# Cross-attention scores split into two 64-row halves of the matmul array, and a new order inside each step

## The chip, the cores and the metric

The kernel runs on one Trainium2 chip, on all 8 of its cores; each core works on 4 of the 32 batches and the cores don't talk to each other. The metric is the device time of the slowest core, in microseconds (us). TensorE (PE in the rows; PEld is its weight load) does matmuls, VectorE (DVE) and ScalarE (ACT) read their results, GpSimd (POOL) does small elementwise work, and SyncE (SP) issues most of the DMAs.

## The reference

One decoder layer with layer norms after each block: self-attention, cross-attention to a context of 1444 tokens, and a gated feed-forward block. Cut to what matters here:

```python
x = rmsnorm(x) * ln_w
q = (x @ wq.T).reshape(B, 100, 32, 16)            # 32 query heads
k = (ctx @ wk.T).reshape(B, 1444, 8, 16)          # 8 key heads, each shared by 4 query heads
v = (ctx @ wv.T).reshape(B, 1444, 8, 16)
scores = einsum("bqhd,bkhd->bhqk", q, repeat(k, 4)) / 4
attn = softmax(scores)                            # in float32
out = einsum("bhqk,bkhd->bqhd", attn, repeat(v, 4)) @ wo.T
```

## The kernel before

The program has three stages on every core. `encode` does the self-attention of the 4 batches and projects the context to keys and values. `attend` does the cross-attention. The feed-forward block ends it. A block boundary, at which all engines meet, lies between `encode` and `attend`.

Keys and queries are float32 numbers split in a high and a low part. A stack of 48 rows (`STACK`: three terms of 16 features) lets one matmul add high times high, high times low and low times high. Two key heads ("groups") stand on top of each other in a tile of 128 rows: rows 0 to 47 hold group 0, rows 48 to 95 group 1, and rows 96 and 97 of the query tile hold the high and low part of minus the row's maximum, against ones in the key tile. The query tile is block diagonal: its 800 columns (`COLS`) are 400 queries of group 0, with zeros in the rows of group 1, and 400 of group 1.

`attend` goes through 8 parts (`PARTS`: 4 batches, 2 halves of the key heads), each of 12 key tiles (`KT`) of some 120 tokens, so 96 steps. I number the parts h = 0 to 7 and the steps of a part k = 0 to 11. A step has these pieces, and each engine runs its share of them in program order:

- `scores(s, 0)` and `scores(s, 1)` (line 1731): for each of 2 pairs of key heads, two matmuls give the transposed scores with the maximum already subtracted, one per group, into two PSUM banks. A pair waits until ScalarE has read that pair's scores of the step before.
- ScalarE takes the exponential of a pair (line 1830, 120x800).
- `values(s - 1)` (line 1745): 4 matmuls in column groups of 32, each in two passes, weigh the values with the exponentials of the step before.
- Maxima of a later part: 38 per part (`MAXIMA`), each one matmul of 128 queries by 480 keys (line 120) into one of 3 PSUM banks (`MX`) and one VectorE reduction (line 1861) that frees the bank. Two of the 38 hold the left-over queries ("rest", line 125, three matmuls). They run ahead of the part that needs them by `LEAD` = 5 steps, 3 or 4 in a step, and 4 or 5 in a step in the first 7 steps.
- After the 38th maximum of a part, `turn_maxima` turns them from columns to rows, VectorE splits them in high and low, and SP writes them into the query tile with 6 DMAs (lines 105 and 106).
- At k = 1 the outputs of the part before are turned (`out`); in an even part after the first, the steps k = 2, 4, 6 and 7 (`AFTER`) turn the attended tokens (`o_turned`), project them (`proj`, 12 matmuls), normalize (`norm`) and turn the result (`x2_turned`). Each of these but `norm` takes a turn in the ring of 3 banks as well. VectorE splits what was turned into a high part (line 1915) and a low part (line 1917).
- ScalarE also squares feed-forward weights (line 1844), about one tile every 1.9 steps up to step 85. From these a flag is worked out, which goes through DRAM and for which TensorE waits after the last step.

The order on TensorE in a step comes from `step_work`, which gives four lists:

```python
now = [("max", n) for n in taken(s)]
parts = [now[0:1], now[1:2], now[2:3], now[3:]]
```

TensorE does `scores(s, 0)`, lists 0 and 1, `scores(s, 1)`, list 2, `values(s - 1)`, list 3.

`encode` computes the 38 maxima of the first part itself, one at a time between the matmuls of the context, and its last work is to have SP write the first maxima rows.

Of the kernel before, what the change touches and what calls it, by code (L numbers as in the profile page):

```python
# [23 lines left out]
KV = 8  # L24
# [3 lines left out]
P = 128  # L28
# [27 lines left out]
COLS = 2 * REP * SEQ  # L56
FULL, REST = divmod(COLS, P)
PER_PAIR = FULL * UNITS + 1
MAXIMA = PAIRS * PER_PAIR
# [3 lines left out]
MROW_DMAS = 2 * (PAIRS + 1)  # L63
KST_DMAS = 2 * TERMS
QST_DMAS = 2 * TERMS + TERMS
# [12 lines left out]
def load_key_stacks(queue, keys, kparts, part, loaded):  # L78

    for group in range(2):  # L80
        for r, kind in enumerate((0, 0, 1)):
            at = STACK * group + HD * r
# [4 lines left out]
def load_query_stacks(queue, queries, rest_queries, qparts, b, loaded):  # L87

    for group in range(2):
        for r, kind in enumerate((0, 1, 0)):  # L90
            at = STACK * group + HD * r
            src = qparts[kind, b].rearrange("a (g d i) t -> g d a (i t)", g=2, i=REP)[group]
            cols = slice(group * REP * SEQ, (group + 1) * REP * SEQ)
            queue.dma_start(queries[at:at + HD, :, cols].bitcast(F32), src).then_inc(loaded, 16)
            if group == 1:
                rest = rest_queries[at:at + HD, :, (UNITS - 1) * REST:UNITS * REST].bitcast(F32)
                queue.dma_start(rest, src[:, :, REP * SEQ - REST:REP * SEQ]).then_inc(loaded, 16)


def load_maxima_rows(queue, queries, part, high, low, loaded):  # L100

    for r, (rows, rest) in enumerate((high, low)):
        to = queries[2 * STACK + r:2 * STACK + r + 1, part * PAIRS:(part + 1) * PAIRS, :].bitcast(F32)
        for a in range(PAIRS):
            queue.dma_start(to[:, a, 0:FULL * P], rows[a * FULL:(a + 1) * FULL, :].bitcast(F32)).then_inc(loaded, 16)
        queue.dma_start(to[:, :, FULL * P:COLS], rest[:, :].bitcast(F32)).then_inc(loaded, 16)


def maximum(n):

    h, rest = divmod(n, MAXIMA)
    pair, rest = divmod(rest, PER_PAIR)
    tile, unit = divmod(rest, UNITS)
    return h, pair, tile, unit


def scores_to_reduce(nc, out, queries, rest_queries, keys, tile, unit):

    if tile < FULL:
        return nc.tensor.matmul(out[:, 0:UN[unit]], queries[:, tile * P:(tile + 1) * P], keys[:, U0[unit]:U0[unit] + UN[unit]],  # L120
                                start=True, stop=True)

# [161 lines left out]
def encode(nc, x, xT, ctxT, wqkv, bqk, bv, wout, bout, wqT, lnw, wkvT, head_mask, stage, xT_f, bv_b, bqk_b, mask, prob, xT_h, xT_l, w_h, w_l, xb,  # L284
           vaug, kst0, kst1, qst0, qrest0, mrow_h, mrow_l, mrest_h, mrest_l, kst1_in, kst1_ones, mrow_in, x1_out, qparts, kparts):
# [1849 lines left out]
```

## Time and profile before

| | |
|---|---|
| median of 3 runs | 571.05 us (570.79 to 572.41) |
| time of the profiled execution | 572.19 us |
| its span on the slowest core (core 0) | 570.4 us |
| spans of all cores | 565.7 to 570.4 us |
| mean granted TensorE clock, of full speed | 0.972 to 0.979 |
| busy share of TensorE, VectorE, ScalarE, GpSimd | 90%, 59%, 51%, 26% |

A matmul's busy time runs from its first column to its modelled end, and matmuls overlap, so a busy TensorE need not be one at its peak. Times in rows are from the start of the span.

### The profile page before, as it was taken

The page shows a single profiled execution, that of the slowest core. Times are in us where ns is not written, and L with a number is a line of the kernel's source. Part 1 is how long each engine was busy: PE and PEld are TensorE (multiplying, and loading weights), DVE is VectorE, ACT ScalarE, POOL GpSimd, SP SyncE. Part 2 cuts the span into 40 slices and gives each one's busy share as a digit, 9 for nine tenths or more (in the row PEclk, how much of TensorE's full clock was granted, in tenths as well). Part 3 has the DMA queues.
Part 4 walks back from the last instruction along what each step waited for, and adds up shares of the span by engine and source line. Part 5 has one row for each costly group of instructions (what it writes and reads, how often), then busy time and mean ns, then how long its engine had stood idle before and what let it go on. Part 6 is the DMA issues. An engine that isn't in the chain of part 4 may idle for free.

```text
span 570.4 us, 8806 instructions; the slowest of 8 cores (565.7 to 570.4 us)
## 1 busy us (share of the span) xinstructions
PE 514.2 (90%) x3209; PEld 350.9 (62%) x3209; DVE 336.5 (59%) x605; ACT 290.4 (51%) x470; POOL 147.2 (26%) x176
## 2 busy tenths in 40 slices
PE   4979888798898866999999999999999998999992
PEld 4857666577666645555556555555556443898881
DVE  3743364443476672897777878878787500533346
ACT  4302555435344120458776677767777697422222
POOL 1411958866565427111001001010000000000003
PEclk9989999799998996999999999999999999999997
DMA  8771564574762616946448182662611140222201
GB/s 233 180 222 35 155 181 124 153 144 110 120 205 85 106 56 127 94 116 120 90 85 133 57 128 60 119 116 67 121 57 56 39 123 0 78 72 56 55 2 60
DMA packets 35080, 59.02 MB, mean 103 GB/s; under 512 B 9929, under 2 KB 20874, under 8 KB 35034
## 3 DMA queue, kind: packets, MB, share of 16 engines
q1 hardware_dynamic: 29418, 48.18, 39.2%
q10 hardware_dynamic: 5616, 10.23, 6.6%
q8 instruction: 28, 0.46, 0.4%
q14 instruction: 18, 0.15, 0.1%
HBM read 49.10 MB, written 9.19 MB: 102 GB/s over the span
## 4 chain that ended last, share of the span: by engine, by line
PE 51%; DVE 4%; DMA 3%; issue 1%; ACT 1%; POOL 0%; ACTq 0%; DVEq 0%; POOLq 0%
PE c_ps_st L1731 12%; PE c_ps_pv L1745 11%; PE c_ps_mx L120 10%; DMA low_scratch<-c_size_col 3%; PE f_ps_u L1201 2%; PE f_ps_y L1221 2%; PE f_ps_u L1202 2%; PE f_ps_y L1224 2%; PE f_ps_g L1202 2%; PE f_ps_g L1201 2%; PE c_ps_mx L125 2%; PE c_ps_mx L72 1%; PE c_ps_mx L74 1%; DVE c_pmax L1861 1%; PE c_ps_mx L73 1%
## 5 line engine op out<-in xcount | busy, mean ns | idle before, releaser
L1830 ACT ACTIVATE c_prob<-c_ps_st 120x800 f32<-120x800 f32 (+1 forms) x192 | 156.6, 838 | 80.5 <-PE c_ps_st L1731 77.0
L1861 DVE TENSOR_REDUCE c_pmax<-c_ps_mx 128x1 f32<-128x480 f32 (+1 forms) x252 | 150.7, 651 | 33.2 <-PE c_ps_mx L120 32.7
L1745 PE MATMUL c_ps_pv<-c_prob,vaug 120*17 120x400 f32 (+1 forms) x768 | 83.2, 505 | 2.3 <-issue 2.3
L981 POOL TENSOR_TENSOR e_cx_l<-e_cx_f,e_cx_h 128x480 fp32r<-128x480 f32 (+1 forms) x48 | 61.2, 1284 | 26.8 <-ACT e_cx_h L752 25.8
L1731 PE MATMUL c_ps_st<-c_qst,kst 128*120 128x400 f32 (+1 forms) x144 | 40.8, 374 | 0.2
L1731 PE MATMUL c_ps_st<-qst,kst 128*120 128x400 f32 (+1 forms) x144 | 40.5, 362 | 0.0
L1731 PEld LDWEIGHTS c_ps_st<-c_qst,kst 128*120 128x120 f32 (+1 forms) x144 | 22.4, 182 | 26.5 <-issue 12.6
L1989 POOL CAST gate_h<-c_stage 128x512 fp32r<-128x512 int32 x12 | 7.3, 612 | 117.8 <-DMA c_stage<-gate 117.8
L120 PE MATMUL c_ps_mx<-kst,c_qst 96*128 96x480 f32 (+3 forms) x108 | 37.5, 399 | 0.1
L1731 PEld LDWEIGHTS c_ps_st<-qst,kst 128*120 128x120 f32 (+1 forms) x144 | 24.2, 182 | 18.0 <-issue 15.3
L752 ACT CAST e_cx_h<-e_cx_f 128x480 fp32r<-128x480 f32 (+1 forms) x36 | 21.4, 599 | 26.0 <-PE e_ps_v L634 26.0
L1285 ACT ACTIVATE f_act_g<-f_ps_g,f_gs 128x400 f32<-128x400 f32 (+2 forms) x17 | 9.1, 536 | 46.0 <-PE f_ps_g L1202 45.9
L1745 PEld LDWEIGHTS c_ps_pv<-c_prob,vaug 120*17 120x17 f32 (+1 forms) x768 | 12.8, 95 | 30.0 <-issue 17.1
L1312 DVE SCALAR_TENSOR_TENSOR f_hid<-f_ps_u,f_us,f_act_g 128x400 f32<-128x400 f32 (+2 forms) x17 | 9.5, 560 | 34.0 <-PE f_ps_u L1202 34.0
L936 DVE TENSOR_REDUCE e_pmax<-e_ps_x 128x1 f32<-128x480 f32 (+1 forms) x36 | 22.8, 654 | 8.3 <-PE e_ps_x L120 8.0
L120 PE MATMUL c_ps_mx<-kst,qst 128*128 128x480 f32 (+3 forms) x72 | 26.4, 411 | 0.7 <-DVE x2T_l L1875 0.3
L1844 ACT ACTIVATE c_squares<-c_stage 128x512 f32<-128x512 int32 x42 | 26.3, 625 | 0.0
L632 PE MATMUL e_ps_k<-e_cx_h,e_wkv_h 128*128 128x480 f32 (+1 forms) x48 | 22.5, 469 | 3.2 <-ACT e_vT L762 3.0
L120 PEld LDWEIGHTS c_ps_mx<-kst,c_qst 96*128 96x128 f32 (+1 forms) x108 | 20.1, 188 | 6.9 <-DVE c_pmax L1861 3.3
L826 DVE TENSOR_REDUCE e_smax<-e_ps_s 100x8 f32<-100x800 f32 x16 | 15.8, 986 | 13.0 <-PE e_ps_s L596 13.0
L72 PE MATMUL e_ps_x<-e_xT_h,e_w_h 128*128 128x400 f32 (+1 forms) x48 | 16.9, 352 | 6.0 <-DVE e_w_l L815 4.7
L1221 PE MATMUL f_ps_y<-f_down_h,f_hid_h 128*100 128x512 f32 x56 | 22.2, 396 | 0.0
(223 smaller groups left out, 1073.0 us busy)
## 6 DMA issues: line engine op xcount, KB each, us to landing
e_cx_f<-ctxT SPq DMA_DIRECT2D x32, 240.0 KB, 4.2
kst<-kparts_scratch SPq DMA_DIRECT2D x36, 180.5 KB, 6.4
e_cx_f<-ctxT SPq DMA_DIRECT2D x16, 242.0 KB, 3.9
f_stage<-down SPq DMA_DIRECT2D x14, 256.0 KB, 2.9
c_stage<-gate ACTq DMA_DIRECT2D x13, 256.0 KB, 3.2
c_stage<-up ACTq DMA_DIRECT2D x13, 256.0 KB, 2.9
c_stage<-down ACTq DMA_DIRECT2D x13, 256.0 KB, 2.9
e_stage<-wqkv SPq DMA_DIRECT2D x6, 512.0 KB, 5.9
```

The source lines that it names most:

```text
L72: nc.tensor.matmul(out, ah, bh, start=first and n == 0, stop=False)
L120: return nc.tensor.matmul(out[:, 0:UN[unit]], queries[:, tile * P:(tile + 1) * P], keys[:, U0[unit]:U0[unit] + UN[unit]], start=True, stop ...
L936: nc.vector.reduce_max(pmax[:, pair, tile, unit:unit + 1], scores[:, 0:UN[unit]], AX.X).then_inc(x_read[ring.bank(s)], 1)
L981: nc.gpsimd.tensor_tensor(cx_l[:, n % CX, 0:w], cx_f[:, n % CF, 0:w], cx_h[:, n % CX, 0:w].bitcast(F32), ALU.subtract).then_inc(cx_split, 1)
L1201: nc.tensor.matmul(out, w_high[:, cols], x2T_h[:, c, tokens], start=c == 0, stop=False)
L1202: done = nc.tensor.matmul(out, w_high[:, cols], x2T_l[:, c, tokens], start=False, stop=not low and c == CH - 1)
L1221: nc.tensor.matmul(out, hid_h[:, j % HOLD, tokens], w_high, start=opens, stop=False)
L1731: done = nc.tensor.matmul(ps_st[0:KTN[k], pair, group, 0:REP * SEQ], kst[h % SLOTS][:, pair, K0[k]:K0[k] + KTN[k]], qst[h // HALVES % QB][ ...
L1745: done = nc.tensor.matmul(ps_pv[32 * c:32 * c + VW, 0:REP * SEQ], vaug[0:KTN[k], b, k, GROUPS * part + c, :], prob[0:KTN[k], s % 2, c, :], ...
L1830: nc.scalar.activation(prob[0:KTN[k], s % 2, 2 * pair:2 * pair + 2, :], ps_st[0:KTN[k], pair, :, 0:REP * SEQ], ACT.Exp).then_inc(exp_done[ ...
L1844: nc.scalar.activation(squares[:, :], stage[:, i % STAGES, :], ACT.Square, accum_out=size[:, i - CH:i - CH + 1]).then_inc(squared, 1)
L1861: nc.vector.reduce_max(out, scores, AX.X).then_inc(mx_read, 1)
```

## The change

The two groups now stand at rows 0 and 64 (`ROW`), each with its 48 feature rows and, right below, its two rows for the maximum. The query tile holds 400 columns instead of 800 and no zeros. A scores matmul uses 50 rows of one half, a maximum 48 rows of one half, and neighbours in program order use different halves. The left-over queries stay in full-height matmuls.

In a step, both pairs' scores now come first, then whatever else stands in the third list and all maxima, then the values. `LEAD` is 6, and the first 12 steps take 4 maxima each (the very first 5). The two rest maxima of a part stand at its end. `turn` stays between the two pairs' scores.

The high part of what `o_turned` and `x2_turned` turn is copied by ScalarE, after both exponentials of that step, except for the last batch. The left-over queries are copied by ScalarE inside the chip (`copy_rest_queries`) instead of loaded by 3 DMAs. The maxima are split in high and low before they are turned, by two small VectorE instructions, and one copy after it takes the place of a copy and a subtraction. The maxima rows are written by 8 DMAs instead of 6. The key tile of slot 2 is set to ones at full height, and its load waits for that; the query tile is no longer zeroed.

In `encode` the maxima use a block-diagonal copy of the queries (`qdiag`) and matmuls of full height as before; it is loaded ahead of the split query tile, with 12 DMAs for both instead of 9.

```diff
+ROW = 64
+COLS = REP * SEQ
-PER_PAIR = FULL * UNITS + 1
-MAXIMA = PAIRS * PER_PAIR
+PER_PAIR = FULL * UNITS
+MAXIMA = PAIRS * (PER_PAIR + 1)
-MROW_DMAS = 2 * (PAIRS + 1)
+MROW_DMAS = 2 * 2 * 2
...
+def copy_rest_queries(nc, queries, rest_queries, copied):
+
+    for group in range(2):
+        rows = slice(ROW * group, ROW * group + STACK)
+        first = (UNITS - 1) * REST + group * GROUP_REST
+        nc.scalar.copy(rest_queries[rows, :, first:first + GROUP_REST], queries[rows, :, GROUP_FULL * P:COLS].bitcast(F32)
+                              ).then_inc(copied, 1)
...
     if tile < FULL:
-        return nc.tensor.matmul(out[:, 0:UN[unit]], queries[:, tile * P:(tile + 1) * P], keys[:, U0[unit]:U0[unit] + UN[unit]],
+        group, tile = divmod(tile, GROUP_FULL)
+        rows = slice(ROW * group, ROW * group + STACK)
+        return nc.tensor.matmul(out[:, 0:UN[unit]], queries[rows, tile * P:(tile + 1) * P], keys[rows, U0[unit]:U0[unit] + UN[unit]],
                                 start=True, stop=True)
...
-                    load_query_stacks(nc.sync, qst0, qrest0, qparts, 0, qst0_in)
+                    load_diagonal_stacks(nc.sync, qdiag, qparts, qdiag_in)
+                    load_query_stacks(nc.sync, qst0, qparts, 0, qst0_in)
...
-        LEAD = 5
+        LEAD = 6
...
-            if s < KT - LEAD:
-                return MAXIMA + AHEAD + max(0, -(-(s + 1) * (MAXIMA - AHEAD) // (KT - LEAD)))
+            if s < KT:
+                return MAXIMA + AHEAD + max(0, -(-(s + 1) * ((KT + LEAD) * MAXIMA // KT - AHEAD) // KT))
...
-            parts = [now[0:1], now[1:2], now[2:3], now[3:]]
+            parts = [[], [], now, []]
...
                 for group in range(2):
-                    done = nc.tensor.matmul(ps_st[0:KTN[k], pair, group, 0:REP * SEQ], kst[h % SLOTS][:, pair, K0[k]:K0[k] + KTN[k]],
-                                            qst[h // HALVES % QB][:, h % HALVES * PAIRS + pair, group * REP * SEQ:(group + 1) * REP * SEQ],
-                                            start=True, stop=True)
+                    rows = slice(ROW * group, ROW * group + STACK + 2)
+                    done = nc.tensor.matmul(ps_st[0:KTN[k], pair, group, 0:COLS], kst[h % SLOTS][rows, pair, K0[k]:K0[k] + KTN[k]],
+                                            qst[h // HALVES % QB][rows, h % HALVES * PAIRS + pair, :], start=True, stop=True)
...
+            def turned_high(step, full, high_done, high):
+                kind, b = step
+                act.wait_ge(full, b + 1)
+                nc.scalar.copy(high, ps_mx[:, bank_of(step), 0:CH * SEQ].rearrange("p (c q) -> p c q", c=CH)).then_inc(high_done, 1)
...
                 if k == 0 and h > 0:
                     read_output(h - 1)
+                if k == 0 and h % HALVES == 1 and h // HALVES + 1 < BATCH:
+                    rest_queries(h // HALVES + 1)
+                for kind, at in step_work(s)[2]:
+                    if kind in ("o_turned", "x2_turned"):
+                        highs[kind](at)
...
-                    nc.vector.tensor_reduce(nmax[:, :].rearrange("p (a t) -> p a t", a=PAIRS), pmax[:, h % 2], AX.X, ALU.max,
-                                            negate=True).then_inc(nmax_done, 1)
+                    nc.vector.tensor_reduce(nmax[:, :], pmax[:, h % 2], AX.X, ALU.max, negate=True).then_inc(nmax_done, 1)
+                    dve.wait_ge(nmax_done, h)
+                    nc.vector.tensor_copy(nsplit[:, :, 0, :], nmax[:, :].rearrange("p (g t) -> p g t", t=GROUP_FULL)).then_inc(nhigh_done, 1)
+                    dve.wait_ge(nhigh_done, h)
+                    nc.vector.tensor_tensor(nsplit[:, :, 1, :], nmax[:, :].rearrange("p (g t) -> p g t", t=GROUP_FULL),
+                                            nsplit[:, :, 0, :].bitcast(F32), ALU.subtract).then_inc(nsplit_done, 1)
...
-                dve.wait_ge(full, b + 1)
-                nc.vector.tensor_copy(high, turned).then_inc(high_done, 1)
+                if b == BATCH - 1:
+                    dve.wait_ge(full, b + 1)
+                    nc.vector.tensor_copy(high, turned).then_inc(high_done, 1)
                 dve.wait_ge(high_done, b + 1)
                 nc.vector.tensor_tensor(low, turned, high.bitcast(F32), ALU.subtract).then_inc(mx_read, 1)
...
-                nc.gpsimd.memset(kst[slot][2 * STACK:P].bitcast(F32), 1.0).then_inc(k_ones[slot], 1)
+                nc.gpsimd.memset(kst[slot][:, :, :].bitcast(F32), 1.0).then_inc(k_ones[slot], 1)
```

## Rows read from the trace of the kernel before

**Rows 1.** Busy time in stretches: parts h = 0, 3, 4 and 6 (span, engines, clock, DMA).

```profile
232.00:265.40 33.40, 32.95 (x190) 18.42 (x191) 29.36 (x55) 21.68 (x31) 4.24 (x6) 1.00 0.64 100
...
331.50:362.40 30.90, 30.90 (x194) 17.57 (x193) 24.41 (x46) 24.38 (x40) 2.45 (x4) 1.00 0.49 95
362.40:397.70 35.30, 35.11 (x213) 20.33 (x212) 28.27 (x54) 23.87 (x38) 3.15 (x6) 1.00 0.55 103
...
428.60:459.90 31.30, 31.22 (x197) 16.96 (x195) 18.92 (x38) 23.02 (x37) 0.74 (x2) 1.00 0.22 68
```

**Rows 2.** Chain that ended last, in order of time: start, us on the chain, what.

```profile
307.96 0.23 PE c_ps_mx L72
...
315.65 0.66 PE c_ps_mx L125 x3
...
321.89 0.49 PE c_ps_mx L120
...
326.16 0.56 PE c_ps_st L1731 x2
326.72 0.44 PE c_ps_mx L120 x2
327.15 0.36 PE c_ps_st L1731 x2
327.52 0.22 PE c_ps_mx L120
327.73 0.80 PE c_ps_pv L1745 x8
```

**Rows 3.** Timeline around a plain step of part 3: start us, us, engine, instruction.

```profile
356.95 0.63 PE L1731 MATMUL c_ps_st<-c_qst,kst 128*120 128x400 f32 x2
...
357.61 1.64 ACT L1830 ACTIVATE c_prob<-c_ps_st 120x800 f32<-120x800 f32 x2 [0.73 <-PE c_ps_st L1731]
...
357.83 1.79 DVE L1861 TENSOR_REDUCE c_pmax<-c_ps_mx 128x1 f32<-128x480 f32 x3 [0.58 <-PE c_ps_mx L120]
```

**Rows 4.** ScalarE in part 4, by line: busy us, mean ns of one | idle before.

```profile
L1830 ACT ACTIVATE c_prob<-c_ps_st 120x800 f32<-120x800 f32 (+1 forms) x25 | 20.6, 838 | 10.9 <-PE c_ps_st L1731 10.4
L1844 ACT ACTIVATE c_squares<-c_stage 128x512 f32<-128x512 int32 x6 | 3.7, 622 | 0.0
L1844 ACT ACTIVATION_READ_ACCUMULATOR c_squares<-c_stage 128x1 f32 x6 | 1.2, 193 | 0.0
L1822 ACT COPY c_oT<-c_ps_pv 128x400 f32<-128x400 f32 x1 | 0.5, 493 | 0.7 <-PE c_ps_pv L1745 0.7
```

**Rows 5.** VectorE in part 4, by line: busy us, mean ns of one | idle before.

```profile
L1861 DVE TENSOR_REDUCE c_pmax<-c_ps_mx 128x1 f32<-128x480 f32 (+1 forms) x36 | 21.6, 652 | 4.6 <-PE c_ps_mx L120 4.5
...
L1933 DVE TENSOR_TENSOR x<-c_ps_mx,c_x 100x512 f32<-100x512 f32 x1 | 0.7, 692 | 2.1 <-PE c_ps_mx L74 2.1
L1917 DVE TENSOR_TENSOR c_oT_l<-c_ps_mx,c_oT_h 128x400 fp32r<-128x400 f32 x1 | 0.6, 575 | 0.0
...
L1906 DVE TENSOR_TENSOR c_otok<-c_ps_mx,c_rsum 100x256 f32<-100x256 f32 x1 | 0.4, 424 | 0.0
L1890 DVE TENSOR_TENSOR c_mrow_l<-c_ps_mx,c_mrow_h 12x128 fp32r<-12x128 f32 x1 | 0.3, 279 | 0.1
```

**Rows 6.** Line 596, self-attention's 32-row scores, around 115 us: duration min/median/max, starts.

```profile
L596 PE MATMUL e_ps_s<-e_kdiag,e_qT x16: 327/328/408, 115.0 to 115.6; 32*100 32x200 f32 x16
```

**Rows 7.** Timeline at the boundary from `encode` to `attend`: SP's queue, TensorE, GpSimd.

```profile
212.22 1.56 SPq L105 DMA_DIRECT2D qst<-mrow_h  x2
...
218.13 0.69 PE L1787 MATMUL c_ps_pv<-qrest 1*128 1x400 f32 x1 [5.61 <-POOL c_eps L1972]
218.13 2.50 POOL L1975 MEMSET c_kst<- 32x2888 f32 x1
```

**Rows 8.** Busy time in a stretch after that boundary, with the granted clock (0.50).

```profile
220.00:223.00 3.00, 2.93 (x11) 2.25 (x10) 0.81 (x2) 0.00 (x0) 2.94 (x3) 0.50 0.81 202
```

**Rows 9.** VectorE's timeline near the end of `attend`.

```profile
482.89 0.27 DVE L1953 TENSOR_REDUCE c_size_most<-c_size_row 1x1 f32<-1x128 f32 x1 [18.11 <-DMA c_size_row<-low_scratch]
```

More of the change, by code:

```diff
@@ L109, in maximum, with load_diagonal_stacks @@
-def maximum(n):
[L111 to L114, printed above, removed]
+            queue.dma_start(queries[at:at + HD, :, :].bitcast(F32), src).then_inc(loaded, 16)
+def load_diagonal_stacks(queue, queries, qparts, loaded):
+    for group in range(2):
+        for r, kind in enumerate((0, 1, 0)):
+            at = ROW * group + HD * r
+            src = qparts[kind, 0].rearrange("a (g d i) t -> g d a (i t)", g=2, i=REP)[group]
+            queue.dma_start(queries[at:at + HD, :, group, :].bitcast(F32), src[:, 0:PAIRS]).then_inc(loaded, 16)
@@ new lines, in copy_rest_queries, with load_maxima_rows @@
+def copy_rest_queries(nc, queries, rest_queries, copied):
+    for group in range(2):
+        rows = slice(ROW * group, ROW * group + STACK)
+        first = (UNITS - 1) * REST + group * GROUP_REST
+        nc.scalar.copy(rest_queries[rows, :, first:first + GROUP_REST], queries[rows, :, GROUP_FULL * P:COLS].bitcast(F32)
+                              ).then_inc(copied, 1)
+def load_maxima_rows(queue, queries, part, rows, rest, loaded):
+    for group in range(2):
+        at = ROW * group + STACK
+        to = queries[at:at + 2, part * PAIRS:(part + 1) * PAIRS, :].bitcast(F32)
+        for a in range(PAIRS):
+            first = (group * PAIRS + a) * 2 * GROUP_FULL
+            queue.dma_start(to[:, a, 0:GROUP_FULL * P], rows[first:first + 2 * GROUP_FULL, :].bitcast(F32)).then_inc(loaded, 16)
+            queue.dma_start(to[:, a, GROUP_FULL * P:COLS], rest[a:a + 1, :, group * GROUP_REST:(group + 1) * GROUP_REST].bitcast(F32)
+                            ).then_inc(loaded, 16)
@@ L806, in _ @@
                     nc.scalar.mul(q0_h[:, at[0], :], ps_x[:, ring.bank(s), 0:SEQ], SCALE).then_inc(q0_high, 1)
+                elif step == "max" and at[0] == MAXIMA // 2:
+                    act.wait_ge(qst0_ready, 2)
+                    act.wait_ge(qst0_in, 16 * QST_DMAS)
+                    copy_rest_queries(nc, qst0, qrest0, qrest0_copied)
         @block.vector
@@ L935, in _ @@
                     if tile < FULL:
-                        nc.vector.reduce_max(pmax[:, pair, tile, unit:unit + 1], scores[:, 0:UN[unit]], AX.X).then_inc(x_read[ring.bank(s)], 1)
+                        nc.vector.reduce_max(pmax[:, column(pair, tile), unit:unit + 1], scores[:, 0:UN[unit]], AX.X).then_inc(x_read[ring.bank(s)], 1)
                     else:
@@ L1699, in take_maximum @@
                     pe.wait_ge(k_ones[h], 1)
-                rows = slice(0, P if b < QB else 2 * STACK)
+                if n % MAXIMA == PAIRS * PER_PAIR and b > 0:
+                    pe.wait_ge(qrest_copied, 2 * b)
                 at = part * PAIRS + pair
-                scores_to_reduce(nc, ps_mx[:, bank, :], qst[b % QB][rows, at, :], qrest[b % QB][rows, at, :], kst[h % SLOTS][rows, pair, :],
+                scores_to_reduce(nc, ps_mx[:, bank, :], qst[b % QB][:, at, :], qrest[b % QB][:, at, :], kst[h % SLOTS][:, pair, :],
                                  tile, unit).then_inc(mx_full, 1)
@@ L1857, in take_maximum @@
                 if tile < FULL:
-                    out, scores = pmax[:, h % 2, pair, tile, unit:unit + 1], ps_mx[:, bank, 0:UN[unit]]
+                    out, scores = pmax[:, h % 2, column(pair, tile), unit:unit + 1], ps_mx[:, bank, 0:UN[unit]]
                 else:
```

148 lines of the change are left out of this document (91 added, 57 removed).

## The prediction

> **What bounds the kernel now.** I read the busy time by stretches first, cut at the first exponential of each part of `attend`. Part 0 lasts 33.4 us, the odd parts 30.9, the even parts 2 and 4 with their projection 35.3, part 6 31.3; in part 3 TensorE is busy for all of its 30.90 us, VectorE for 24.41 and ScalarE for 24.38 [rows 1]. The reader is to see that TensorE sets the pace there, and that the two engines behind it have only a fifth to spare. The chain of waits confirms it: in a plain step it never leaves TensorE, and the step is 0.56 + 0.44 + 0.36 + 0.22 + 0.80 = 2.38 us [rows 2]. The first scores pair costs 0.20 more than the second; that is the switch away from the column groups of the values. The timeline of such a step shows what TensorE's results have to wait for: two exponentials take 1.64 us and three reductions 1.79 [rows 3]. So TensorE can be made faster than 2.38 by some 0.3 to 0.6 a step before these two take over, and what counts is whether the new order lets it run ahead of them.
>
> **What halves do to a plain step.** Whether two halves overlap can be read from self-attention's scores: 16 matmul records of 328 ns, each on 32 rows, all start within 0.6 us [rows 6], so four run side by side. I take two neighbours in different halves as one. From the end of the values before: first scores pair 0.38 (0.56 less half of 0.36), second pair 0.18, two maxima together 0.22, a third 0.22, values 0.80 [rows 2]: 1.80 us. ScalarE needs 1.64 [rows 3] plus a square of (3.7 + 1.2) / 6 = 0.82 [rows 4] every 1.9 steps, 2.07 on average. A plain step becomes 2.07, a gain of 0.31, and 1.80 right after a long step, where ScalarE has caught up.
>
> **What the order does to the other steps.** All maxima now stand before the values in a ring of three banks. A fourth use of the ring in a step waits until VectorE has read the first, and the values, the next scores and the next exponentials wait behind it. Times below count from the end of the values before.
>
> Four maxima: the first is written at 0.78, read 0.04 + 0.65 later [rows 5]; the fourth then takes 0.05 + 0.49, the price on the chain of a maximum that waited for VectorE [rows 2], and the values 0.80: 2.81 us. That holds at k = 0 and 6 in parts 1 to 5 and in nearly every step of part 0.
>
> k = 0 with k = 1: those values end at 2.81, ScalarE then copies the output (0.49 [rows 4]), its four transposes take some 0.6, VectorE reads them in 0.70 (0.42 [rows 5] and a reciprocal, which I put at 0.28, the largest of its small instructions [rows 5]), and only then the third maximum (0.54) and the values can follow: 6.1 us for both.
>
> k = 5 has both rest maxima: 0.38 + 0.18 + 0.22 + 2 x 0.66 [rows 2] + a switch + 0.80 = 3.0. k = 6 has `turn` between the scores pairs. It waits for the last rest reduction and three small instructions on VectorE, at most 0.28 each [rows 5], two of them new; with a fourth maximum behind the ring I get 4.1, in even parts with the normalization 4.8.
>
> `o_turned` at k = 2: the exponentials end at 0.42 + 1.64 = 2.06, ScalarE's copy at 2.6 (0.49, taken from its output copy of the same 128x400 [rows 4]), VectorE's low part at 3.2 (0.575 [rows 5]). VectorE, in order, can't reduce a maximum until then, and the third maximum needs this very bank: 3.2 + 0.54 + 0.80 = 4.55 us. `x2_turned` at k = 7 is the same, 4.5. Leaving the high part on VectorE would free the bank about 1 us earlier.
>
> `proj` at k = 4: 12 matmuls of 0.23 [rows 2] after 0.68, the residual 0.69 [rows 5], the third maximum, the values: 5.55; the step behind it, 3.1, since VectorE does the statistics first.
>
> **The sum.** Odd part: 6.1 + 3.0 + 4.1 + 6 x 2.07 + 2 x 1.8 = 29.2 against 30.9 [rows 1], three times -1.7. Parts 2 and 4: 6.1 + 4.55 + 1.8 + 5.55 + 3.1 + 4.8 + 4.5 + 1.8 + 3 x 2.07 = 38.4 against 35.3, twice +3.1. Part 6: its first six steps are those of an even part, 21.1; the others have no maxima and take some 12.1 by ScalarE: 33.2 against 31.3, +1.9. Part 0: 3.4 for five maxima, eight steps of 2.81, 3.3 twice with a rest maximum, 4.1 with `turn`: 36.6 against 33.4, +3.2 (it takes 49 maxima instead of 46).
>
> End of `encode`: SP issues the maxima rows one after the other at up to 0.78 each [rows 7], and the engines meet right after the last. Two issues more and one small VectorE instruction more are on this path: +1.6. After step 85 nothing counts: the flag leaves then, and VectorE waits 18.11 us for it [rows 9], longer than the ten steps that are left.
>
> Together -5.1 + 6.2 + 1.9 + 3.2 + 1.6 = +7.8 us. The profiled execution took 572.19 and would take 580.0; the median of the runs is 1.14 lower, so I say 579.
>
> At nothing I put: the three DMA issues more for the queries in `encode` (SP is about five context chunks ahead there; 2.3 us at 0.78 each [rows 7] if not); the key tile of slot 2, which waits for its 2.50 us memset [rows 7] and is needed some 20 us later (SP's sending of the first queries stands behind it and has to wait for results about as long); the rest copies on ScalarE (0.49 each at most, in the step where it waits for the values anyway); SP's 8 instead of 6 writes of later maxima rows (1.6 us more, and `LEAD` starts them a step earlier).
>
> **The drain.** Between half-height maxima stand some 27 blocks of full-height work (`turn`, `out`, rest, `o_turned`, `proj`, `x2_turned`). The one switch that the rows price costs 0.20, between other forms [rows 2]; I take 0.12, nearer to it than to nothing, for each way, two a block. At 0 the sum is 6.5 less, at 0.20 4.3 more: 572.5 to 583. This rule speaks against the change: the Trainium skill, "TensorEngine Tiling (Array Packing)", Key Properties, says that a change of tiling mode, unlike a change of tile, drains TensorE. By it every one of these switches costs a drain and the upper end holds; by the row alone it may be the column groups that cost it.
>
> **Rivals.**
> - *Faster: ScalarE's copy comes in time.* If the copies in the five `o_turned` and `x2_turned` steps end before VectorE is through with the older maxima, the third maximum doesn't wait; each of them costs 2.2 instead of 4.5: 579 - 11.6 = 567. It decides when the copy ends before about 1.2 us into the step. Against it: the copy stands behind both exponentials, which can't end before 2.06.
> - *Faster still: the readers alone are the bound.* If what one engine waits is made up by the next steps, a part takes what its busiest engine needs: odd 12 x 2.07 + 0.49 = 25.4, even 28.3 on VectorE [rows 1] less two high parts of 0.57 plus the 2.1 of idle that `proj` leaves it [rows 5] = 29.3. That is 28 us less in parts 1 to 5 and some 3 in part 6, plus the 1.6: 542. Against it: three banks hold one step's maxima and no more. The Trainium skill, same page, PSUM Bottleneck, has this rule: tiling speeds up TensorE but not the reading of PSUM, which then may be the bound. No row of before decides it, as TensorE is the bound there.
> - *Slower: the clock falls.* The granted clock is 1.00 (2.4 GHz) in all these parts [rows 1]. After the 5.61 us without a matmul at the boundary [rows 7] it is 0.50 (1.2 GHz) [rows 8]. The new waits are about 2.3 us. If each of the five brought a fall that costs 3 us (half of some 6 at half rate), 594.
> - *Slower: the halves don't overlap.* Then a plain step stays at 2.38, which takes back 0.31 in some 34 steps, and the special steps lose 0.4 to 0.6 each: about 603. Rows 6 speak against it.
>
> **Chances.** Forecast 0.61 (its own range 571 to 586: both ends of the drain and a little for the steps that I walked), copy in time 0.14, readers alone 0.11, clock 0.09, no overlap 0.05. The range of 557 to 591 leaves out the readers' case, the missing overlap and the upper part of the clock's. A difference under 0.3% (1.7 us) can't be told from none here. Faster 0.26 (the two faster rivals and a trace of the forecast's low end), same 0.07, slower 0.67.
>
> **What would show it.** In the new profile, plain steps of about 2.07 us with ScalarE hardly idle; scores and maxima starting in twos a few ns apart; in k = 2 and 7 of parts 2 and 4, VectorE waiting some 1.5 us or more for ScalarE's copy and TensorE for VectorE; parts 2 and 4 longer than before, odd ones shorter, part 0 some 36 us; `attend` starting 1.6 us later. I am wrong if even parts get shorter: then the waits in the ring are smaller than walked. A clock below 1.00 in `attend`, or matmuls one after the other, would put me too low.

## The result and the profile after

The changed kernel takes 643.67 us (median of 4 runs, 635.97 to 656.79); the kernel before, beside it, 571.73. The ratio is 1.1186 (95% interval 1.1152 to 1.1219). Some executions, whatever the kernel, run with the cores of one die at a lower clock and take longer; the ratios, here and below, leave them out. The direction was as predicted; the size was not: +72 us by the medians, +68 by the ratio, where I had +7.8.

The profiled execution took 645.56 us. Its cores differ, all running the same program:

```profile
core 0: 629.1 us, clock 0.846
...
core 7: 643.4 us, clock 0.823
```

Core 7 sets the time; core 0 is read here, since five others lie within 4 us of it. Busy time of core 0 in stretches, columns as in [rows 1]: first parts 0, 3, 4 and 6, then stretches cut where the granted clock changes.

```profile
229.90:279.10 49.20, 44.51 (x193) 17.79 (x193) 31.45 (x59) 20.64 (x31) 4.24 (x6) 0.65 0.51 78
...
364.00:401.70 37.70, 36.78 (x196) 14.55 (x194) 24.61 (x47) 23.64 (x41) 2.47 (x4) 0.68 0.36 74
401.70:449.00 47.30, 42.55 (x214) 17.97 (x212) 27.36 (x54) 23.88 (x41) 3.20 (x6) 0.71 0.45 80
...
486.70:522.10 35.40, 31.35 (x193) 12.91 (x191) 16.37 (x35) 23.05 (x39) 0.74 (x2) 0.90 0.21 59
...
343.50:387.80 44.30, 43.00 (x188) 16.75 (x182) 23.23 (x42) 21.53 (x36) 2.47 (x4) 0.50 0.34 67
387.80:411.70 23.90, 20.95 (x153) 8.35 (x149) 18.65 (x36) 17.77 (x30) 1.23 (x2) 1.00 0.54 92
411.70:418.60 6.90, 6.90 (x28) 3.64 (x27) 2.17 (x4) 3.75 (x6) 1.23 (x2) 0.51 0.85 165
418.60:428.80 10.20, 8.71 (x51) 3.78 (x53) 8.02 (x20) 3.85 (x6) 0.74 (x2) 1.00 0.09 25
428.80:473.20 44.40, 43.17 (x188) 16.97 (x180) 23.14 (x42) 22.26 (x38) 2.46 (x4) 0.50 0.32 60
```

The reader is to see the last column but two. In [rows 1] it is 1.00 in every part; now it is 0.65, 0.68, 0.71, 0.90. Core 0 falls to 0.50 (1.2 GHz) seven times in `attend`, at 234.2, 271.8, 326.4, 343.5, 411.7, 428.8 and 497.1, and stays there for 6.8 to 44.4 us. And the stretches at 0.50 are those in which TensorE is busiest: 43.00 of 44.30 us, against 20.95 of 23.90 at 1.00.

The timeline of core 0 shows a plain step at either clock, between them the step with `o_turned` of part 4, and first the start of `attend`:

```profile
216.38 0.69 PE L1848 MATMUL c_ps_pv<-qrest 1*128 1x400 f32 x1 [6.53 <-POOL c_eps L2064]
...
395.19 0.62 PE L1793 MATMUL c_ps_st<-c_qst,kst 50*120 50x400 f32 x4
...
395.65 0.74 PE L150 MATMUL c_ps_mx<-c_kst,qst 48*128 48x480 f32 x3
...
396.32 0.87 PE L1806 MATMUL c_ps_pv<-c_prob,vaug 120*17 120x400 f32 x8
...
407.75 1.56 ACT L1914 ACTIVATE c_prob<-c_ps_st 121x800 f32<-121x800 f32 x2 [1.02 <-PE c_ps_st L1793]
407.81 0.37 PEld L1821 LDWEIGHTS c_ps_mx<-c_ident,c_otok 100*128 100x128 f32 x4 [0.26 <-DVE c_pmax L1950]
...
409.20 0.50 ACT L1894 CAST c_oT_h<-c_ps_mx 128x400 fp32r<-128x400 f32 x1
409.80 0.57 DVE L2009 TENSOR_TENSOR c_oT_l<-c_ps_mx,c_oT_h 128x400 fp32r<-128x400 f32 x1 [2.09 <-ACT c_oT_h L1894]
...
410.43 0.48 PE L150 MATMUL c_ps_mx<-c_kst,qst 48*128 48x480 f32 x1 [1.64 <-DVE c_oT_l L2009]
...
438.62 1.02 PE L1793 MATMUL c_ps_st<-qst,kst 50*120 50x400 f32 x4
...
439.35 1.57 ACT L1914 ACTIVATE c_prob<-c_ps_st 120x800 f32<-120x800 f32 x2 [1.66 <-PE c_ps_st L1793]
439.44 1.00 PE L150 MATMUL c_ps_mx<-kst,c_qst 48*128 48x480 f32 x3
440.08 1.79 DVE L1950 TENSOR_REDUCE c_pmax<-c_ps_mx 128x1 f32<-128x480 f32 x3 [1.42 <-PE c_ps_mx L150]
...
440.38 1.54 PE L1806 MATMUL c_ps_pv<-c_prob,vaug 120*17 120x400 f32 x8
```

At 1.00 the four half-height scores take 0.62 us, as long as two at full height did [rows 3]: the halves do overlap. At 0.50 the scores take 1.02, the values 1.54, and the step 3.22 us (441.84 less 438.62, the next step's scores); VectorE and ScalarE, whose durations are unchanged, now wait 1.42 and 1.66 us for TensorE. At half clock the halves are slower than the full height was at full clock (2.38).

### The profile page after: what moved, and what is told of

It reads as the page before. It is cut to its first block, busy times and chain, and to the rows that moved or that the text cites. A ratio compares the mean times of both kernels' runs of the same rounds, so it can differ in the third digit from the quotient of the medians.

```text
span 643.4 us, 8835 instructions; the slowest of 8 cores (627.8 to 643.4 us)
## 1 busy us (share of the span) xinstructions
PE 566.3 (88%) x3209; PEld 332.6 (52%) x3209; DVE 334.1 (52%) x607; ACT 288.1 (45%) x484; POOL 143.2 (22%) x175
## 4 chain that ended last, share of the span: by engine, by line
PE 49%; DVE 9%; issue 2%; ACT 2%; DMA 2%; POOL 0%; ACTq 0%; DVEq 0%; POOLq 0%
PE c_ps_pv L1806 14%; PE c_ps_st L1793 10%; PE c_ps_mx L150 8%; DVE c_pmax L1950 3%; PE f_ps_u L1255 2%; PE f_ps_y L1275 2%; PE f_ps_u L1256 2%; PE f_ps_y L1278 2%; DMA c_stage<-down 2%; PE f_ps_g L1256 2%; PE f_ps_g L1255 2%; PE c_ps_mx L74 2%; ACT c_prob L1914 1%; PE c_ps_mx L159 1%; PE c_ps_mx L75 1%
## 5 line engine op out<-in xcount | busy, mean ns | idle before, releaser
L1914 ACT ACTIVATE c_prob<-c_ps_st 120x800 f32<-120x800 f32 (+1 forms) x192 | 150.6, 837 | 152.4 <-PE c_ps_st L1793 148.9
L1806 PE MATMUL c_ps_pv<-c_prob,vaug 120*17 120x400 f32 (+1 forms) x768 | 115.9, 686 | 0.7 <-ACT c_prob L1914 0.7
L150 PE MATMUL c_ps_mx<-kst,c_qst 48*128 48x480 f32 (+1 forms) x108 | 38.4, 556 | 7.6 <-DVE c_pmax L1950 2.8
L1793 PEld LDWEIGHTS c_ps_st<-qst,kst 50*120 50x120 f32 (+1 forms) x144 | 15.5, 255 | 38.5 <-issue 36.9
L1793 PE MATMUL c_ps_st<-c_qst,kst 50*120 50x400 f32 (+1 forms) x144 | 30.0, 478 | 4.1 <-ACT c_prob L1914 4.0
L1793 PEld LDWEIGHTS c_ps_st<-c_qst,kst 50*120 50x120 f32 (+1 forms) x144 | 13.7, 211 | 38.5 <-ACT c_prob L1914 19.9
L1793 PE MATMUL c_ps_st<-qst,kst 50*120 50x400 f32 (+1 forms) x144 | 33.2, 541 | 0.0
L150 PE MATMUL c_ps_mx<-kst,qst 48*128 48x480 f32 (+1 forms) x72 | 28.7, 599 | 4.5 <-DVE c_pmax L1950 2.6
L150 PEld LDWEIGHTS c_ps_mx<-kst,c_qst 48*128 48x128 f32 x108 | 19.7, 263 | 18.4 <-DVE c_pmax L1950 6.7
L877 DVE TENSOR_REDUCE e_smax<-e_ps_s 100x8 f32<-100x800 f32 x16 | 15.8, 986 | 12.6 <-PE e_ps_s L635 12.5
L1278 PE MATMUL f_ps_y<-f_down_h,f_hid_l 128*100 128x512 f32 x56 | 22.0, 393 | 0.0
```

Of the source, the lines that this page charges most:

```text
L150: return nc.tensor.matmul(out[:, 0:UN[unit]], queries[rows, tile * P:(tile + 1) * P], keys[rows, U0[unit]:U0[unit] + UN[unit]], start=True ...
L1278: done = nc.tensor.matmul(out, hid_l[:, j % HOLD, tokens], w_high, start=False, stop=last)
L1793: done = nc.tensor.matmul(ps_st[0:KTN[k], pair, group, 0:COLS], kst[h % SLOTS][rows, pair, K0[k]:K0[k] + KTN[k]], qst[h // HALVES % QB][ro ...
L1806: done = nc.tensor.matmul(ps_pv[32 * c:32 * c + VW, 0:REP * SEQ], vaug[0:KTN[k], b, k, GROUPS * part + c, :], prob[0:KTN[k], s % 2, c, :], ...
L1914: nc.scalar.activation(prob[0:KTN[k], s % 2, 2 * pair:2 * pair + 2, :], ps_st[0:KTN[k], pair, :, 0:REP * SEQ], ACT.Exp).then_inc(exp_done[ ...
```

## The experiments

Three explanations stood against each other. *Height*: half-height work leaves the clock down. *Waits*: TensorE's new idle time in the ring brings it down. *Overlap*: two halves running at once do. Steps are counted from the first exponential of one to that of the next.

**1. The new order at full height**: the kernel before with the order, the pacing and ScalarE's copies of the change, and nothing in halves.

```diff
-            parts = [now[0:1], now[1:2], now[2:3], now[3:]]
+            parts = [[], [], now, []]
...
-        LEAD = 5
+        LEAD = 6
```

> The kernel before (full-height matmuls) with only the new order of a step, LEAD 6, the new pacing and the high copies on ScalarE; so the same waits as in the changed kernel, behind the ring and behind ScalarE's copy. Theory 'height' (half-height matmuls let the clock fall and don't bring it back; the waits matter little): granted clock 1.00 in attend, and by the walk of the prediction with plain steps of 2.4 us and four-maxima steps of about 3.2 some 595 to 605 us. Theory 'waits' (the idle time of TensorE behind the ring brings the clock down): clock 0.50 for long stretches of attend here too, and over 630 us.

Measured: 598.85 us, ratio 1.0482 (1.0452 to 1.0513). Two stretches of 40 us on core 0:

```profile
310.00:350.00 40.00, 34.99 (x208) 19.00 (x206) 26.66 (x52) 23.14 (x39) 3.15 (x6) 1.00 0.48 86
...
390.00:430.00 40.00, 36.55 (x209) 20.02 (x207) 26.20 (x52) 22.95 (x38) 4.02 (x8) 0.96 0.41 79
```

The waits are all there (the `o_turned` steps take 4.48 and 4.56 us, TensorE is idle for 5.01 of 40 us), and the clock is 1.00 but for one dip of 3.4 us. Each of the eight cores has one such dip, in the `x2_turned` step of part 4 or the `o_turned` step of part 6; before, no core has any in `attend`. So the order with its pacing and copies costs 28 us by itself, as *height* had it, and the waits alone bring the clock down once and for 3.4 us, not for long.

**2. Halves in the old order**: the changed kernel with the four lists of before.

```diff
-            parts = [[], [], now, []]
+            parts = [now[0:1], now[1:2], now[2:3], now[3:]]
```

> The changed kernel with only the four lists of a step put back as before (one maximum after the first pair's scores, one more, one after the second pair, the rest after the values). Theory 'height': the clock still spends long stretches at 0.50 in attend, over 600 us. Theory 'waits': it stays at 1.00 nearly throughout, and with plain steps of 1.8 to 2.1 us the time is 555 to 575 us.

Measured: 590.11 us (before: 570.87). Two cores of one execution, spans 580.9 and 551.1:

```profile
core 0: us, PE busy (x) PEld busy (x) DVE busy (x) ACT busy (x) POOL busy (x), PEclk, DMA share, GB/s
232.70:338.50 105.80, 105.69 (x450) 44.33 (x448) 62.27 (x117) 52.98 (x84) 7.31 (x11) 0.50 0.39 73
...
core 5: us, PE busy (x) PEld busy (x) DVE busy (x) ACT busy (x) POOL busy (x), PEclk, DMA share, GB/s
233.70:257.60 23.90, 23.90 (x98) 10.23 (x97) 14.05 (x24) 9.54 (x12) 3.00 (x4) 0.50 0.58 94
257.60:544.40 286.80, 277.09 (x1837) 148.16 (x1836) 194.41 (x388) 191.19 (x319) 20.40 (x36) 1.00 0.38 81
```

Core 0 has TensorE busy for 105.69 of 105.80 us and the clock at 0.50 throughout. Idle time can't be what holds it down. Both cores fall in the second step of part 0; core 5 comes back 81 us earlier, and from there stays at 1.00 in the same code. The other six fall for 65 us there and for 37.5 us later. The time is in neither range: below that of *height* (over 600) and above that of *waits* (555 to 575).

**3. One full-height filler a step, and maxima of one half next to each other.** Both on the changed kernel; the filler is a matmul of 128 rows by 400 columns ahead of pair 0's scores, overwritten. The other puts all maxima of a half before those of the other half, so that neighbouring maxima don't overlap.

```diff
+                for group in range(1 if pair == 0 else 0):
+                    nc.tensor.matmul(ps_st[0:KTN[k], pair, group, 0:COLS], kst[h % SLOTS][:, pair, K0[k]:K0[k] + KTN[k]],
+                                     kst[h % SLOTS][:, pair, 0:COLS], start=True, stop=True)
```

```diff
-    i, group = divmod(i, 2)
-    tile, unit = divmod(i, UNITS)
+    group, i = divmod(i, GROUP_FULL * UNITS)
+    tile, unit = divmod(i, UNITS)
```

> The changed kernel with one matmul more per step: 128 rows by 400 columns, keys by keys, into the bank of the first pair's scores, which overwrite it. The results stay as they are, the waits too, and each step has some 0.3 us more work on TensorE (0.18 and a switch). Theory 'height': the clock is at 1.00 for more of attend than the 0.5 to 0.6 it has in the changed kernel, and the time falls in spite of the work, to 585 to 615 us. Theory 'waits': the clock falls in the same places, and the time is that of the changed kernel (some 640) or more.

> The changed kernel with the maxima of a pair in order of their group, so that neighbours use the same half and don't overlap; the rest is unchanged. Theory 'overlap' (it is the shorter busy time of TensorE, not the height, that lets the clock fall): TensorE streams the maxima one after the other, about 0.2 us longer a step, the clock is at 1.00 for clearly more of attend and the time is below 620 us. Theory 'height' and theory 'waits': clock and time as in the changed kernel within 2%, 630 to 655 us.

Measured: 708.56 us (of two runs, 692.41 and 724.72) and 674.79. With the filler the clock is at 0.50 for 82 us on core 0, with maxima by group a plain step at half clock takes up to 3.62 us instead of 3.22, its three maxima 1.40 instead of 1.00:

```profile
235.80:317.80 82.00, 78.30 (x287) 31.28 (x291) 38.99 (x72) 31.00 (x49) 5.46 (x8) 0.50 0.35 59
```

```profile
396.12 1.40 PE L150 MATMUL c_ps_mx<-kst,qst 48*128 48x480 f32 x3
```

*Overlap* isn't supported: with much less of it the clock is no better. (The time is also above the 630 to 655 of the other two theories.) One filler a step doesn't bring the clock back, so *height*, as I had put it there (585 to 615), missed, and the time is one that *waits* allowed; experiments 1 and 2 speak against *waits*. The filler is paid at half rate (plain steps 3.84 us).

**4. One kind of work at full height**: in the changed kernel the scores alone, then the maxima alone, read a tile of queries with zeros in the other half. `qdiag` holds only part 0's queries and stands in for every part, and the exponential is scaled, so the output is another; instructions and waits are the same.

```diff
-                    done = nc.tensor.matmul(ps_st[0:KTN[k], pair, group, 0:COLS], kst[h % SLOTS][rows, pair, K0[k]:K0[k] + KTN[k]],
-                                            qst[h // HALVES % QB][rows, h % HALVES * PAIRS + pair, :], start=True, stop=True)
+                    done = nc.tensor.matmul(ps_st[0:KTN[k], pair, group, 0:COLS], kst[h % SLOTS][:, pair, K0[k]:K0[k] + KTN[k]],
+                                            qdiag[:, pair, group, :], start=True, stop=True)
```

> The changed kernel with its transposed scores alone at 128 rows (the queries of the first part with zeros in the other half stand in for those of every part, and the exponential takes a twentieth of its argument, so that it stays finite; the output is another, the instructions and waits are the same). Maxima stay in halves. Theory 'what counts is how much of TensorE's work is at full height': with 4 of the 8 or so matmuls of 400 or 482 columns at full height the clock stays at 1.00 in most of attend, and plain steps take about 2.2 us (1.8 plus two matmuls that no longer overlap): 600 to 620. Theory 'the maxima alone decide' or 'the waits decide': the clock falls as in the changed kernel, and the time is 650 to 690.

> The changed kernel with the maxima alone at 128 rows (again the first part's queries with zeros in the other half, and a twentieth in the exponential; the output is another), the transposed scores in halves. Same two theories as for the scores: if the share of full-height work decides, the clock is 1.00 in most of attend, as in the run with everything at full height in the new order (599 us), and the time is 585 to 605; if the half-height scores are enough to bring the clock down, it is 640 to 690.

Measured: 611.98 us, ratio 1.0712 (1.0677 to 1.0748), and 596.06, ratio 1.0433 (1.0400 to 1.0466). A part without and one with a projection, scores first, then maxima:

```profile
275.20:308.20 33.00, 31.62 (x194) 14.70 (x193) 24.42 (x47) 23.48 (x39) 2.46 (x4) 1.00 0.41 80
308.20:349.40 41.20, 35.91 (x214) 17.78 (x212) 27.54 (x54) 23.78 (x40) 3.16 (x6) 1.00 0.43 80
```

```profile
341.60:372.50 30.90, 29.62 (x194) 12.35 (x192) 24.71 (x48) 24.08 (x42) 2.46 (x4) 1.00 0.47 92
372.50:411.50 39.00, 33.83 (x214) 14.95 (x212) 27.30 (x54) 23.83 (x40) 3.20 (x6) 1.00 0.52 96
```

Both as *height* expected. With the maxima at full height seven of eight cores still fall at the `o_turned` step of part 2, for 3.4 us, and part 2 of core 0, which falls a second time in it, takes 43.5 us instead of 39.0; with the scores all eight fall in part 0, for 10 to 21 us.

**5. The high copies back on VectorE**, in the changed kernel.

```diff
-                if b == BATCH - 1:
-                    dve.wait_ge(full, b + 1)
-                    nc.vector.tensor_copy(high, turned).then_inc(high_done, 1)
+                dve.wait_ge(full, b + 1)
+                nc.vector.tensor_copy(high, turned).then_inc(high_done, 1)
```

> The changed kernel with the four copies of turned tiles back on VectorE. The step with the turned tokens took 4.57 us with a fall of the clock in it, because TensorE waited behind ScalarE's copy. Theory 'the clock falls where TensorE waits that long, in halves': those steps come back to 3.2 to 3.6 us, the falls at the third step of parts 2, 4 and 6 are gone, and the time is 600 to 620. Theory 'the halves alone decide, the wait is only where it shows first': the clock falls in the next step or two all the same, and the time is 630 to 650.

Measured: 639.76 us, ratio 1.1199 (1.1171 to 1.1226): no gain beside 641.78 and 635.97. The `o_turned` step of part 4 on core 5:

```profile
404.09 0.57 DVE L2003 CAST c_oT_h<-c_ps_mx 128x400 fp32r<-128x400 f32 x1 [0.79 <-PE c_ps_mx L1821]
404.70 0.57 DVE L2005 TENSOR_TENSOR c_oT_l<-c_ps_mx,c_oT_h 128x400 fp32r<-128x400 f32 x1
...
405.33 0.48 PE L150 MATMUL c_ps_mx<-c_kst,qst 48*128 48x480 f32 x1 [0.93 <-DVE c_oT_l L2005]
```

The step takes 3.67 us instead of 4.58, the 1 us or so that the prediction gave to this variant, and the clock doesn't fall in it, though it still does in that of part 6. (TensorE's wait is 0.93 instead of 1.64.) It falls five steps later, as that of `x2_turned` begins, and stays low for 24 us there and 44 in part 2. A shorter wait moves the fall; it doesn't remove it: the second theory of the two.

**6. A burst after the fall**: halves in the old order with 16 full-height matmuls in a row ahead of the scores of step 3.

```diff
+                if pair == 0 and s == 3:
+                    for _ in range(16):
+                        nc.tensor.matmul(ps_st[0:KTN[k], pair, 0, 0:COLS], kst[h % SLOTS][:, pair, K0[k]:K0[k] + KTN[k]],
+                                         kst[h % SLOTS][:, pair, 0:COLS], start=True, stop=True)
```

> The halves with the old order of the four lists, plus 16 matmuls of 128 rows by 400 columns in a row ahead of the scores of step 3, whose result is overwritten. Without them this kernel took 590 us; its granted clock was 0.50 from 232.7 to 338.5, and on the one core where it rose at 257.6 the span was 551.1 instead of 580.9. Theory 'a run of full-height work lifts the clock, and the old order then holds it': the clock is 1.00 from about 242 on all cores, and the time is 550 to 560. Theory 'the steps of part 0 pull it down whatever comes ahead of them': it falls again within a step or two, and the time is 590 to 600, the burst (3 to 6 us) on top.

Measured: 582.5 us, ratio 1.0201 (1.0182 to 1.0221), between the two. The clock rises with the burst on all eight cores. Three then keep it through part 0, among them core 5 (span 549.8); five fall again there, core 1 at 262.8 (span 580.3):

```profile
262.80:337.90 75.10, 75.10 (x327) 31.82 (x321) 43.60 (x82) 41.11 (x70) 4.29 (x7) 0.50 0.43 75
```

TensorE has no idle time at all in these 75.10 us, and stays at 0.50.

**7. Part 0's maxima at full height**, real work this time: `qdiag` is loaded a second time, with the queries of part 1, and the maxima that part 0 takes read it. Old order, the rest in halves. Two variants: VectorE's copies as in 5, and the pacing of before.

```diff
+                if h == 1 and tile < FULL:
+                    group, i = divmod(tile, GROUP_FULL)
+                    nc.tensor.matmul(ps_mx[:, bank, 0:UN[unit]], qdiag[:, pair, group, i * P:(i + 1) * P],
+                                     kst[1][:, pair, U0[unit]:U0[unit] + UN[unit]], start=True, stop=True).then_inc(mx_full, 1)
```

> The halves with the old order of the four lists, but the maxima that part 0 takes (those of part 1) at full height, from a second load of the tile of queries with zeros that encode uses; everything later stays in halves. No work is added but six transfers. Theory 'a dense stretch of half-height work at the start of part 0 brings the clock down, and the old order holds it once it is up': the clock is 1.00 from the start of part 0 to its end and later on all cores, part 0 takes 33 to 35 us, the later parts 27.0, 31.8, 27.0, 31.8, 26.3 and 29.5 as in the core with the span of 549.8, and the time is 543 to 548. Theory 'the old order only holds it on some cores by luck': the clock falls in part 1 or 2 on several cores and the time is 560 to 590.

> The same, with the four high copies of turned tiles back on VectorE. In the old order the step with the turned tokens took 2.61 us and the next 2.3, with ScalarE's copy; with VectorE's copy its own busy time in even parts rises by about 0.7 us a copy. Theory 'in the old order the place of the copies is worth little': within 2 us of the run beside it. Theory 'ScalarE's copies cost as they do in the new order': 4 to 8 us faster than it.

> The same as the first, with the pacing of the kernel before (five steps of lead, four or five maxima a step in the first seven steps and then three). If the even pacing is worth what part 0 shows, this is 0 to 4 us slower than the first; if the lead of five steps frees later steps, within 1 us.

Measured: 573.38 us (568.19 to 611.98, ratio 0.9983, 0.9954 to 1.0012), 570.92 and 571.51; the three can't be told apart, nor from before (571.24). Core 3 of the first:

```profile
225.30:262.80 37.50, 34.02 (x184) 16.68 (x184) 30.61 (x55) 14.78 (x18) 8.17 (x10) 1.00 0.78 108
262.80:337.90 75.10, 75.10 (x328) 31.66 (x321) 43.70 (x82) 41.09 (x70) 4.29 (x7) 0.50 0.43 74
```

So the expected 543 to 548 missed, and the second theory, that the old order holds the clock only on some cores, came true. The full-height maxima keep it at 1.00; the fall comes where their halves begin, in the ninth step (core 3 alone), or as late as part 4 (three cores, core 0 at 378.0), or not at all in `attend` (four cores; core 1 has a span of 550.0).

**8. Four fillers in every step of part 0**, old order; then the same four over 64 rows; then three in its first ten steps; then four in every step of the changed kernel.

```diff
+                if pair == 0 and h == 0:
+                    for _ in range(4):
+                        nc.tensor.matmul(ps_st[0:KTN[k], pair, 0, 0:COLS], kst[h % SLOTS][:, pair, K0[k]:K0[k] + KTN[k]],
+                                         kst[h % SLOTS][:, pair, 0:COLS], start=True, stop=True)
```

> The halves with the old order and, in each of the twelve steps of part 0, four matmuls of 128 rows by 400 columns ahead of the scores, overwritten. Theory 'full-height work among the halves holds the clock': 1.00 through part 0, steps of it 3.1 to 3.4 us, part 0 near 39 us, time 549 to 556. Theory 'only a whole stretch at full height does, or none of it': the clock falls in part 0 on most cores, 580 to 610.

> The same as four_fillers_in_part_0 (559.8 us, clock 1.00 through part 0), but each filler over 64 rows in place of 128; the columns, their number and their place are the same. Theory 'TensorE only has to be kept busy': the clock stays at 1.00, steps of part 0 take 3.1 to 3.2 us, and the time is 555 to 562. Theory 'the height decides': the clock falls in the second step of part 0 as without fillers, steps there take 4.8 to 5.2 us, and the time is 595 to 615.

> Three full-height fillers in each of the first ten steps of part 0, where four_fillers_in_part_0 had four in all twelve. If that is still enough, part 0 takes 36.0 to 37.5 us and the time is 552 to 559; if four were near the limit, the clock falls in part 0 on some cores, and the time is 565 to 600.

> The changed kernel with four full-height fillers of 400 columns ahead of pair 0's scores in every step, overwritten. Theory 'enough full-height work holds the clock in the new order too': 1.00 in most of attend, plain steps 2.5 us (1.8 plus four of about 0.17), and the time is 635 to 655. Theory 'the longer waits of the new order bring it down in halves whatever is added': the clock falls as in the changed kernel, plain steps at half clock take 4.5 us, and the time is 700 to 760.

Measured: 559.77 us, ratio 0.9798 (0.9775 to 0.9821): with useless work in part 0, whose plain steps take 3.13 us where halves alone took 2.45 at 1.00 (core 5 of experiment 2), this beats both kernels. (It is 4 us above what I had expected; ScalarE stands still in part 7, last section.) Over 64 rows: 578.64. Three: 567.09, ratio 0.9930 (0.9883 to 0.9978). New order: 666.7, ratio 1.1667 (1.1599 to 1.1735). Part 0 of core 2 with four fillers, then, with the 64-row ones, the stretch at 0.50 of core 2 and what follows the fall on core 1:

```profile
231.40:270.00 38.60, 38.28 (x237) 19.36 (x236) 29.97 (x57) 20.70 (x30) 4.23 (x6) 1.00 0.50 84
```

```profile
235.20:286.40 51.20, 51.20 (x215) 27.03 (x214) 27.10 (x50) 18.62 (x28) 4.21 (x6) 0.50 0.25 53
...
243.10:269.70 26.60, 26.34 (x196) 15.57 (x193) 22.82 (x44) 16.07 (x25) 4.24 (x6) 1.00 0.39 99
```

Same columns, same place, same number, half the rows: at full height all eight cores stay at 1.00 through part 0, at half height all fall in its second step, and six of them stay at 0.50 for 51.2 us with TensorE never idle. (Two come back after 6.8 and 10.2 us.) In the other three executions 2, 4 and 5 cores have a mean clock as low as these six (at most 0.933); with full-height fillers no core of either execution is below 0.965. This is the run that tells height from being busy. Two things in it don't fit a rule by height alone. All eight rises come while TensorE does nothing but half-height matmuls and the values, and core 1 then holds 1.00 in the same work. So the 578.64 lies between the theories' ranges (555 to 562 and 595 to 615). With three fillers, six cores fall in part 0 and two don't, as I had it for four being near the limit; here is core 0:

```profile
234.40:265.10 30.70, 30.70 (x113) 14.05 (x113) 14.37 (x24) 8.97 (x13) 2.99 (x4) 0.50 0.45 78
```

In the new order core 3 falls for 6.8 us at the start of part 0; then four fillers hold the clock for 88.8 us, until it falls in the `o_turned` step of part 2:

```profile
242.80:331.60 88.80, 79.87 (x507) 39.92 (x505) 56.46 (x107) 46.60 (x75) 6.68 (x10) 1.00 0.42 83
331.60:341.80 10.20, 10.20 (x35) 5.66 (x34) 1.79 (x3) 4.35 (x8) 0.61 (x1) 0.50 0.13 37
```

Its 666.7 us lie between what I had for either theory: falls remain, but of some 3 to 17 us, not 44, at the price of the fillers (plain steps 2.71).

**What is shown and what is open.** Shown: the long stretches at the low clock go with half-height work, not with idle time (2, 6, 8), and the new order's waits add more than one dip of 3.4 us only where the work is in halves (1 against the changed kernel). The switching between heights isn't what holds the clock up: one filler a step switches as often as four (3 against the last of 8). Open: why cores with the same code part, so that a fall lasts 24 us on one and 106 on another; what ends a fall in half-height work alone; and how far the sequence of small steps before a fall matters, which no run took apart.

## Why the prediction was wrong

**The step that failed** is the clock. Every term of the sum took the granted clock of before, 1.00 [rows 1], as that of after. The rival that gave it up saw five falls, tied them to the 2.3 us waits of the copies, and priced each at 3 us, half of some 6 at half rate. Two things in it were wrong. A fall needs no such wait: the first, at 234.2, is in part 0, where nothing is copied. And a fall needn't end soon: in the old order core 0 spent 106 us at 0.50. On core 0 of the changed kernel all seven rises come during `proj` or within 2 us of the two rest maxima, the largest full-height blocks that are left; on its eight cores 50 of the 52 rises in parts 0 to 6 do. For the places the rival was nearly right: three of the seven falls are in `o_turned` steps and two in the step ahead of `x2_turned`.

**The sizes.** Against the walked parts at full clock, core 0 has 49.1 for 36.6, 37.6, 37.7 and 37.7 for 29.2, 47.4 and 47.3 for 38.4, 35.4 for 33.2: 12.5 + 25.4 + 17.9 + 2.2 = 58.0 us, the price of half clock (an estimate, since it leans on the walk for the steps at full clock). The rest of the 65.6 us between the forecast for the profiled execution (580.0) and its time is core 7, 14.3 us longer than core 0 at a lower clock, less 3.7 at the boundary and some 3 in part 7 and behind it.

**The walked steps held where the clock was 1.00.** Four maxima 2.81 to 2.86 (2.81); k = 0 with k = 1 6.01 (6.1); k = 5 3.12 (3.0); k = 6 3.47 to 3.76 in odd parts (4.1) and 4.22 in part 2 of core 5 (4.8), so both too long; `o_turned` 4.57 and 4.58 with the fall at its end (4.55), and for the reason given: ScalarE's copy behind two exponentials, VectorE 2.09 us idle for it, TensorE 1.64 for VectorE; `x2_turned` 4.38 (4.5); plain 1.79 to 2.14 on core 0 (2.07, and 1.80 behind a long step). The two halves of the change, run separately, give +28 us (experiment 1) and, nearly all at full clock, 549.8 on core 5 of experiment 6, against 568.7 on that core before: -18.9. Added, +9, close to the +7.8 of the forecast, which took the clock as full. That they add is my assumption.

**The boundary** was wrong: +1.6 said, and the first exponential of core 0 comes at 229.9 instead of 232.0. Over the eight cores it comes at 229.0 to 232.0, before at 229.2 to 232.1, so core 0's 2 us are within what cores differ by, and no delay shows. SP's issues took 0.57 to 0.63 each, not the 0.78 of [rows 7] that I used. No run followed this further.

**The rivals.** The copy in time: no, it ends at 409.70, 1.95 us after the first exponential of its step began. The readers alone: no, in the steps with copies VectorE stands idle, and where the clock held behind such a step (experiment 5) the next took 2.06 us, no less than a plain one. No overlap: no, four half-height scores take 0.62 us. The drain: with the walked steps within 0.12 us of the forecast but for k = 6, there is no sign of more than the 0.12 per switch that I took.

**What I could have read.** The row of before at 0.50 [rows 8] stands for full-height work, which brought the clock back soon after. No row of before had long half-height work, so the trace couldn't tell; but it couldn't tell the opposite either, and the case in which the whole of `attend` runs at half clock, some 3.2 us a plain step, belonged among the bounds. The Trainium skill, "TensorE: Matmul & The Clock Gate", What's actually happening, ties the low clock to an engine that has been idle and the full one to an engine that has been busy. By that a TensorE at 105.69 of 105.80 us should be at full clock; here it was at half, so by these runs busy isn't the whole condition.

## What to carry to other kernels

Before splitting a contraction to let halves run side by side, ask what full-height work is left in that stretch, and look at the granted clock first: here some 20 us were to be won in the old order at full clock, and 58 were lost in the new one at half. The same program may part on its eight cores, so read each core's clock, and don't take a core that kept it as proof. Where the clock fell, four full-height matmuls in each step of the first part cost 0.68 us a step and gave back 30 us (590.11 to 559.77), as long as the order kept the maxima between the scores.

## What the runs showed of the hardware

- TensorE at half clock with no idle time in its records: 105.69 of 105.80 us, and 75.10 of 75.10.
- The same code on two cores of one execution: 0.50 for 105.8 us on one, 23.9 on the other (spans 580.9 and 551.1).
- With a run of 16 full-height matmuls the clock rose from 0.50 to 1.00 on all eight cores, 10.2 us after its fall. With four half-height ones a step it rose on two cores after 6.8 and 10.2 us and on six after 51.2, with no full-height work near; with none added, one core rose after 23.9.
- In the kernel with four fillers ScalarE stood for 4.53 us in part 7 on core 0, with no releaser on its core, and the clock fell behind it; seven of eight cores show such a stand of 2 to 4.6 us. It wasn't tried what causes it.

```profile
462.73 2.46 ACT L1918 ACTIVATE c_prob<-c_ps_st 120x800 f32<-120x800 f32 x3 [4.53 <-remote]
```
